# Operands from PSUM, a later addition of y, a later norm and another order of transfers in a decoder layer

## The edit

The second softplus moves ahead of the scans, its exponential held in PSUM and its last sum behind scan 0. TensorE copies the VectorE pieces of groups 1 to 4 into PSUM by a product with the identity (`bring`), and VectorE subtracts from there; the two pieces of group 5 become one instruction. y is copied and added in the fourth quarter of the next step, not the third. The norm of the first batch is applied behind the last scan and the last statistics, ahead of the values' low part. Both turns of the first tile's keys are issued ahead of the four B loads of the second batch.

```diff
--- before.py
+++ after.py
@@ -135,7 +135,6 @@
 
         def two_tiles(t, k):
             return t[:, k:k + 2, :].rearrange("p k n -> p (k n)").bitcast(fp32)
-        sp_e = [spt[:, 0:HW], two_tiles(Vc[1], 0)]
         sp_l = [spt[:, HW:2 * HW], x1_all[:, HW:2 * HW]]
         sp_r = [two_tiles(Vc[1], 2), two_tiles(Vc[1], 4)]
         sp_u = [two_tiles(Vc[0], 4), two_tiles(Vc[0], 6)]
@@ -172,7 +171,8 @@
         SR = pb("SR", 6)
         PS = [SR[:, 0:1024], SR[:, 1024:2048]]
         PTT = SR[:, 2048:3072]
-        PO, PG = pb("PO", 1), pb("PG", 1)
+        POG = pb("POG", 2)
+        PO, PG = POG[:, 0:512], POG[:, 512:1024]
 
         def ring(n):
 
@@ -181,6 +181,8 @@
         kvp = [PS[0][:, 0:512], PS[0][:, 512:1024], PO[:, :], PG[:, :]]
 
         scn = [PS[0], PS[1]]
+
+        sp_e = [spt[:, 0:HW], POG[:, :]]
         kvb = [PO[:, :], PG[:, :], PTT[:, 0:512], PTT[:, 0:512]]
         yp = [PTT[:, 512 + 256 * k:768 + 256 * k].rearrange("p (t n) -> p t n", t=2) for k in range(2)]
         dtp = [[PS[0][:, c * SX:(c + 1) * SX] for c in range(HC)],
@@ -192,7 +194,7 @@
 
         S = {n: sem(n) for n in (
             "ld_wx", "ld_small", "ld_be", "const_ready", "xp_mm", "xp_sb", "bc_out", "dtl_mm", "sp_abs",
-            "sp_exp", "sp_ln", "sp_diff", "sp_max", "sp_inv", "sp_v", "A_exp", "A_ready", "qkw_ready", "split_v", "split_p", "dt_ready",
+            "sp_exp", "sp_ln", "sp_diff", "sp_max", "sp_inv", "sp_v", "A_exp", "A_ready", "qkw_ready", "split_v", "split_p", "st_mm", "dt_ready",
             "split_hi_v", "split_hi_a", "split_hi_p",
             "zc_ready", "y_ev", "xd_ready", "u_ready", "dA_ready", "dBx_ready", "h_ready", "g_ready", "pair_added", "y_mm",
             "r_ev", "kv_mm", "k_sq", "rk_tmp", "k_r", "k_hi", "k_lo", "v_hi", "v_lo",
@@ -267,12 +269,10 @@
                 sp.wait_ge(S["g_ready"], NCH * (HC - 1) + c + 1)
                 c_chunk(1, c)
 
-            next_b(0)
             turn_k(0, 0)
-            next_b(1)
             turn_k(0, 1)
-            next_b(2)
-            next_b(3)
+            for c in range(NCH):
+                next_b(c)
             turn_k(1, 0)
             next_c(0)
             turn_k(1, 1)
@@ -540,8 +540,7 @@
             sp_abs(0)
             sp_logs(0)
             sp_abs(1)
-            for c in range(HC):
-                act.activation(dt_s[:, HC + c, :], dtp[1][c], ACT.Relu, bias=dtb_s[:, c:c + 1]).then_inc(S["sp_max"], 1)
+            sp_logs(1)
             act.wait_ge(S["A_ready"], 1)
             act.wait_ge(S["zc_ready"], 1)
 
@@ -620,8 +619,10 @@
                 if at == 3 and 0 <= r < CT:
                     ctx_v_high(r, 1)
 
+            exps(0, 0)
+            for c in range(HC):
+                act.activation(dt_s[:, HC + c, :], dtp[1][c], ACT.Relu, bias=dtb_s[:, c:c + 1]).then_inc(S["sp_max"], 1)
             act.wait_ge(S["qkw_ready"], 2)
-            exps(0, 0)
             for Q in range(QUARTERS):
                 j, c = divmod(Q, NCH)
                 ctx_k_high(Q)
@@ -629,14 +630,12 @@
                     exps((Q + 1) // NCH, (Q + 1) % NCH)
                 if Q < 4:
                     split_high(Q + 1)
-                if Q == 4:
-                    sp_logs(1)
                 if Q == 8:
                     split_high(5)
                 if c == 2:
-                    if j:
-                        y_evac(j - 1)
                     x_skip(j)
+                if c == 3 and j:
+                    y_evac(j - 1)
                 ctx_kv(Q)
             y_evac(STEPS - 1)
             ctx_kv(QUARTERS)
@@ -762,9 +761,12 @@
                     dve.wait_ge(pc_ld[g], 16)
                     dve.tensor_copy(pc[0][:, at, :], stg[g][:, k, :]).then_inc(S["split_hi_v"], 1)
                     dve.wait_ge(S["split_hi_v"], k + 1)
-                else:
-                    dve.wait_ge(S["split_hi_a"], at - GRP_LD + 1)
-                dve.tensor_tensor(pc[1][:, at, :], stg[g][:, k, :], pc[0][:, at, :], ALU.subtract).then_inc(S["split_v"], 1)
+                    dve.tensor_tensor(pc[1][:, at, :], stg[g][:, k, :], pc[0][:, at, :], ALU.subtract)\
+                        .then_inc(S["split_v"], 1)
+                    return
+                dve.wait_ge(S["split_hi_a"], at - GRP_LD + 1)
+                dve.wait_ge(S["st_mm"], 2 * (g - 1) + k + 1)
+                dve.tensor_tensor(pc[1][:, at, :], ptb[k], pc[0][:, at, :], ALU.subtract).then_inc(S["split_v"], 1)
 
             dve.wait_ge(S["ld_small"], 16 * N_SMALL)
             dve.tensor_tensor(qkw[:, :], qkw[:, :], knw_s[:, :], ALU.mult).then_inc(S["qkw_ready"], 1)
@@ -773,6 +775,12 @@
                 split(i, 0)
                 split(i, 1)
 
+            def both_splits(g):
+                at = g * GRP_LD
+                dve.wait_ge(S["split_hi_a"], at - GRP_LD + 2)
+                dve.tensor_tensor(pc[1][:, at:at + 2, :], stg[g][:, 0:2, :], pc[0][:, at:at + 2, :], ALU.subtract)\
+                    .then_inc(S["split_v"], 2)
+
             splits(0)
             dve.wait_ge(S["A_exp"], 1)
             dve.tensor_scalar(A_s[:, :], A_s[:, :], -1.0, None, ALU.mult).then_inc(S["A_ready"], 1)
@@ -781,9 +789,12 @@
             def sp_error(b):
 
                 dve.wait_ge(S["sp_exp"], b + 1)
+                if b:
+                    dve.wait_ge(S["sp_ln"], b + 1)
+                d = (sp_u, sp_e)[b][b]
                 dve.tensor_scalar(sp_u[b], sp_e[b], 1.0, None, ALU.add).then_inc(S["sp_v"], 1)
                 dve.wait_ge(S["sp_v"], 3 * b + 1)
-                dve.scalar_tensor_tensor(sp_u[b], sp_u[b], -1.0, sp_e[b], ALU.add, ALU.subtract).then_inc(S["sp_diff"], 1)
+                dve.scalar_tensor_tensor(d, sp_u[b], -1.0, sp_e[b], ALU.add, ALU.subtract).then_inc(S["sp_diff"], 1)
 
             def sp_positive(b):
                 dve.wait_ge(S["sp_abs"], HC * (b + 1))
@@ -791,21 +802,26 @@
                     dve.tensor_scalar(dt_s[:, HC * b + c, :], dtp[b][c], dtb_s[:, c:c + 1], 0.0, ALU.add, ALU.max)\
                         .then_inc(S["sp_max"], 1)
 
-            def sp_sum(b):
-                r, l, u = sp_r[b], sp_l[b], sp_u[b]
-                d = flat(dt_s[:, HC * b:HC * b + HC, :])
+            def sp_correct(b):
+                r, l, u = sp_r[b], sp_l[b], (sp_u, sp_e)[b][b]
                 dve.wait_ge(S["sp_diff"], b + 1)
                 dve.wait_ge(S["sp_inv"], b + 1)
                 dve.tensor_tensor(u, u, r, ALU.mult).then_inc(S["sp_v"], 1)
                 dve.wait_ge(S["sp_v"], 3 * b + 2)
-                dve.tensor_tensor(l, l, u, ALU.subtract).then_inc(S["sp_v"], 1)
+                dve.tensor_tensor((l, u)[b], l, u, ALU.subtract).then_inc(S["sp_v"], 1)
+
+            def sp_sum(b):
+                d = flat(dt_s[:, HC * b:HC * b + HC, :])
                 dve.wait_ge(S["sp_v"], 3 * b + 3)
                 dve.wait_ge(S["sp_max"], HC * (b + 1))
-                dve.tensor_tensor(d, d, l, ALU.add).then_inc(S["dt_ready"], 1)
+                dve.tensor_tensor(d, d, (sp_l, sp_e)[b][b], ALU.add).then_inc(S["dt_ready"], 1)
 
             sp_positive(0)
             sp_error(0)
+            sp_correct(0)
             sp_sum(0)
+            sp_error(1)
+            sp_correct(1)
 
             def k_low(j, blk, bank):
                 dve.wait_ge(S["k_hi"], 2 * j + blk + 1)
@@ -874,8 +890,6 @@
                 r, at = divmod(Q - KV_FROM - 2, 4)
                 if 0 <= r < CT:
                     if at == 0:
-                        if r == 0:
-                            dve.wait_ge(S["sp_diff"], NB)
                         ctx_v_low(r, 0)
                     if at == 1:
                         k_low(r, 0, kvb[0])
@@ -886,27 +900,24 @@
             for Q in range(QUARTERS):
                 j, c = divmod(Q, NCH)
                 scan(j, c)
+                if Q == 0:
+                    sp_sum(1)
                 if Q < 4:
                     splits(Q + 1)
-                if Q == 5:
-                    sp_error(1)
-                if Q == 6:
-                    sp_sum(1)
                 if Q == 9:
-                    splits(5)
-                if c == 2 and j:
+                    both_splits(5)
+                if c == 3 and j:
                     y_add(j - 1)
                 ctx_lows(Q)
                 if Q == 22:
                     dve.wait_ge(S["r_ev"], HC + 1)
                     stats(0)
-                if Q == 26:
-                    apply_norm(0)
             y_add(STEPS - 1)
             dve.wait_ge(S["r_ev"], NB * HC + 1)
             stats(1)
+            apply_norm(0)
+            apply_norm(1)
             ctx_v_low(CT - 1, 0)
-            apply_norm(1)
             k_low(CT - 1, 0, kvb[0])
             k_low(CT - 1, 1, kvb[1])
             ctx_v_low(CT - 1, 1)
@@ -1134,12 +1145,25 @@
                 pe.wait_ge(S["split_v"], 2 * n)
                 pe.wait_ge(S["split_p"], 2 * n)
 
+            def bring(g):
+
+                for k in range(2):
+                    pe.wait_ge(pc_ld[g], 16)
+                    if g > 1:
```

(10 more changed lines are left out.)

## What the kernel has to compute

```python
A = -exp(A_log); xp = x @ x_proj_w.T                     # x: (2, 256, 512), 16 states
dt = softplus(xp[..., :16] @ dt_proj_w.T + dt_proj_b)    # log(1 + exp(v))
dA = exp(dt[..., None] * A); dBx = dt[..., None] * B[:, :, None, :] * x[..., None]
h = dA_t * h + dBx_t;  y_t = einsum('bdn,bn->bd', h, C_t) # scan over 256 positions
x = layernorm(x + y + D * x)
k = rms_norm(kv @ Wk); v = kv @ Wv                       # kv: context rows, then x
```

## Baseline

| what | value |
|---|---|
| time, median of 3 runs | 852.76 us (851.45 to 852.76) |
| profiled execution: its own time, its span | 856.87 us, 855.0 us |
| PE, DVE, ACT, POOL busy, share of the span | 86%, 73%, 55%, 47% |
| 24 to 76 us (52 us): DVE, POOL, ACT busy | 49.3, 51.5, 32.6 us |
| 110 to 190 us (80 us): PE, DVE, ACT, POOL busy | 65.7, 72.2, 51.6, 65.7 us |
| 212 to 290 us (78 us): PE, DVE busy | 71.4, 30.6 us |
| wait of ACT L555 (dA) for DVE L839 (the product with C), 24 to 212 us | 46.8 us |
| wait of PE L1100 (context blocks) for DVE L813 (keys, low part), 24 to 212 us | 33.0 us |
| wait of DVE L829 (addition of y) for ACT L587 (copy of y), 24 to 212 us | 12.2 us |

### One profiled run, no edit

One profiled execution on the slowest core, in us unless ns is written; L12 is line 12 of the kernel. 1 busy time (PEld: TensorE's weight loads), 2 busy tenths in 40 slices (PEclk: granted clock), 3 DMA queues, 4 the chain that ended last, 5 costly groups with the idle time before them and its releaser, 6 DMA issues.

```text
span 855.0 us, 15360 instructions
## 1 busy us (share of the span) xinstructions
PE 738.3 (86%) x5432; PEld 452.8 (53%) x5432; DVE 625.5 (73%) x998; ACT 474.3 (55%) x1054; POOL 403.4 (47%) x347
## 2 busy tenths in 40 slices
PE   5164588878799899999999979999999999889995
PEld 2041344444444566676676656666665766644442
DVE  4899689899333688687697767786776977548666
ACT  4663566655355677567476555574675765323222
POOL 2996868883141253423354144144234535047771
PEclk7586888999999999999999989999999999999998
DMA  7700353211423689779688587697686976902211
GB/s 245 307 0 1 93 129 65 29 31 26 123 49 62 187 130 190 141 139 165 125 172 148 104 156 140 107 174 155 126 171 120 172 156 119 213 24 76 98 49 49
DMA packets 246457, 101.91 MB, mean 119 GB/s; under 512 B 230048, under 2 KB 230112, under 8 KB 245488
## 3 DMA queue, kind: packets, MB, share of 16 engines
q1 hardware_dynamic: 244432, 100.76, 55.5%
q10 hardware_dynamic: 1952, 0.19, 0.2%
HBM read 43.18 MB, written 1.11 MB: 52 GB/s over the span
## 4 chain that ended last, share of the span: by engine, by line
PE 48%; DVE 23%; issue 11%; ACT 8%; POOL 7%; DMA 2%; SPq 0%; DVEq 0%; ACTq 0%; POOLq 0%
PE SR L1372 9%; PE PG L1231 8%; PE PO L1270 6%; DVE mx L953 6%; PE PG L1207 5%; PE SR L1246 4%; PE PO L1100 3%; DVE SR L836 3%; PE SR L1100 3%; POOL RB L395 2%; PE PG L1100 2%; PE SR L1249 2%; DVE RA L767 2%; PE PG L1217 2%; DVE RA L933 2%
## 5 line engine op out<-in xcount | busy, mean ns | idle before, releaser
L705 ACT ACTIVATE RB<-SR,negb,cq 128x768 f32<-128x768 f32 x128 | 126.9, 991 | 136.6 <-DVE negb L960 134.6
L473 POOL TENSOR_TENSOR cq<-ssq,half 128x4 f32<-128x4 f32 x32 | 32.5, 1014 | 269.9 <-DVE ssq L927 269.9
L414 POOL TENSOR_TENSOR RB<-RB 128x512 f16<-128x512 f32 x96 | 128.9, 1343 | 8.0
L953 DVE TENSOR_REDUCE mx<-SR 128x1 f32<-128x768 f32 x128 | 121.3, 948 | 5.9 <-PE SR L1249 5.9
L1246 PE MATMUL SR<-kTc,RA 128*128 (+1 forms) x384 | 105.6, 384 | 5.6 <-issue 4.7
L1270 PE MATMUL PO<-RA,RB 128*128 128x128 f16 x768 | 106.7, 221 | 0.0
L1270 PE MATMUL PO<-RA,Vc_hi 128*128 128x128 f16 x1024 | 94.0, 221 | 3.6 <-DVE RA L938 2.8
L412 POOL TENSOR_SCALAR RB<-RB 128x512 f16<-128x512 f32 x96 | 76.4, 796 | 23.6 <-PE SR L1372 15.5
L1372 PE MATMUL SR<-RB 128*128 128x512 f16 x384 | 85.0, 384 | 2.8 <-DVE RB L863 1.7
L1270 PEld LDWEIGHTS PO<-RA,Vc_hi 128*128 (+1 forms) x1024 | 74.4, 101 | 19.2 <-issue 3.3
L395 POOL TENSOR_TENSOR RB<-RB,Vc_lo 128x1024 f32<-128x1024 f32 x32 | 78.6, 2469 | 9.8 <-PE SR L1117 9.5
(11 more groups left out here) (163 smaller groups left out, 1346.4 us busy)
## 6 DMA issues: line engine op xcount, KB each, us to landing
RB<-wa SPq DMA_DIRECT2D x48, 256.0 KB, 4.2
RB<-wb SPq DMA_DIRECT2D x48, 256.0 KB, 4.0
RB<-scratch SPq DMA_DIRECT2D x16, 512.0 KB, 5.4
kTc<-pieces SPq DMA_DIRECT2D x4, 1024.0 KB, 8.8
RA<-be SPq DMA_DIRECT2D x1, 2048.0 KB, 7.9
RB<-xT SPq DMA_DIRECT2D x4, 256.0 KB, 4.3
Vc_hi<-pieces SPq DMA_DIRECT2D x1, 1024.0 KB, 17.7
RB<-pieces SPq DMA_DIRECT2D x1, 1024.0 KB, 19.6
```

The costliest lines, as they stand in the source:

```text
L414: last = pool.tensor_tensor(w[1][:, c, :], f[:, c, :], w[0][:, c, :], ALU.subtract)
L705: act.activation(Pb[s % RING], ring(ph + s)[0], ACT.Exp, scale=cq[:, h, t:t + 1], bias=negb[:, s:s + 1], accum_out=lsum[:, s:s + 1]).then_ ...
L953: dve.reduce_max(mx[:, s:s + 1], ring(ph + s)[0], AX.X).then_inc(S["mx_done"], 1)
```

## Forecast, written ahead of the run

Until the last scan at 209 us VectorE was taken as the bound, GpSimd and the key loop close behind. 10.9 + 9 + 8 + 5 + 3 - 6 - 2 = 28 us, hence 825 us, 8 times in 10 between 816 and 837.

## Measured

Change in run time: -3.3%.

| kernel | median, us | lowest to highest, us | ratio to the kernel before, 95% interval |
|---|---|---|---|
| before | 852.76 | 851.45 to 855.12 | 1 |
| changed | 825.39 | 824.50 to 826.41 | 0.9668 (0.9642 to 0.9695) |

The account below looks back on a forecast made before the run.

Parts of the forecast that it names:

- Pieces from PSUM save 10.9 us of VectorE: Groups 1 to 4 on VectorE: eight subtractions fall from 15.7 us to 5 with the float operand in PSUM; 10.9 us saved.
- The second softplus saves 9 us net: Between scans: 12.2 us leave; four passes run ahead of scan 0, which starts 1.6 us later, one behind; 9 us net.
- The wait of 8 us goes back to the order of two transfers: Before the second addition of y: the 8.05 us wait comes from a key turn behind a B load; turned ahead, nothing.
- A later addition of y saves 1 us in each of five steps: Later steps: waits of some 1.3 us at the addition of y mostly go a quarter later; 1 us in each of five.
- The norm saves 3 us and the longer end costs 2: First norm, 4.1 us in the chain, becomes about 1 us; eighth value block and transposes follow the norms, 2 us lost.
- VectorE waits some 6 us for the first keys' scale: GpSimd, full from 24 to 76 us, speeds up little, so VectorE waits for the first keys' scale, about 6 us lost.
- The rival by which GpSimd and the loop over the keys keep 20 us a step: Scan stage: old pace holds, savings become waiting, late start and longer end remain; 857 us, chance of slower 0.03.

## Afterwards

### Why the prediction was right

The forecast was 825 us, from a sum of 28 us; the kernel takes 825.39 us, 27.4 us less than before. The main cause is that VectorE's own program sets the length of the scan stage in the changed kernel (from 67 to 178.7 us it never waits), and that 27 us of work and 8.5 us of waiting left it: its stretch from the first to the last scan fell from 182.7 to 147.2 us. About half comes from the pieces and the second softplus (with the pieces back in SBUF, and the softplus back in SBUF and between the scans, the kernel took 841.74 us, 15.4 us more by the ratios), the other half from the order of the work and the one instruction of group 5 (that same kernel was still 13.0 us faster than the kernel before). Of the single parts the later copy and addition of y are worth most: with them alone put back the kernel took 836.46 us.

Point by point, with the step as it was forecast:

- Pieces from PSUM save 10.9 us of VectorE. They took 15.7 us and take 5.1. The "over 2 us each" of the forecast holds for three of the four pairs; one pair took 2.72 us. While GpSimd works, a subtraction with two operands in SBUF took 1.4 to 2.2 us on the average of a pair, with one in PSUM 0.68 us. The Trainium skill, "SBUF — State Buffer", section "Who interferes with whom", says that a VectorE instruction with two SBUF inputs contends with a GpSimd instruction that reads SBUF; the traces agree, with these numbers.
- The second softplus saves 9 us net. Its passes between the scans fell from 12.2 to 1.2 us and scan 0 moved from 26.3 to 27.0 us, 10.3 us net. VectorE's work ahead of them stood 0.8 us earlier in this trace, as transfers landed earlier; without that scan 0 would start 1.5 us later, near the 1.6 of the forecast. Three of the four passes ahead of it ran beside GpSimd's products, at 1.23 us each. How much is due to PSUM and how much to the earlier place is not shown.
- The wait of 8 us goes back to the order of two transfers, and with the turns ahead it costs nothing. It is gone, but the order alone is worth less: with only the two key turns behind the B loads again the kernel took 829.59 us, and VectorE waited 4.2 us. In the chain of the kernel before, the keys' high part, a quarter of dA and the copy of y still lay between the landing of the turn at 102.8 us and the addition at 105.96 us. So the later place of y may account for a part; no run put back both.
- A later addition of y saves 1 us in each of five steps. This term was too small. The waits after the 8 us one add up to 7.2 us in the trace of before, and all are gone: 4.2 us at the addition of y and 3.1 at the values' low part, which the forecast did not count. In the changed kernel the old place costs 9.7 us in the trace: 2.75 ahead of the eighth scan, which follows the first keys, about 2 in each of three steps, and 0.4 and 0.7 in two more. VectorE's own work fits into 17.4 us a step, while the loop over the keys, with the addition in it, took 19.2 and 19.5 us in two of those three.
- The norm saves 3 us and the longer end costs 2. The norm's 4.2 us left the scans, and the stretch behind the last scan grew by 3.8 us, where the two had been put at 1 us for the norm and 2 for the rest. The extra wait is that of TensorE, 5.05 us for the last values' low part (1.4 before), which now follows both norms. With the norm alone put back the kernel took 826.23 us, the same within the interval.
- VectorE waits some 6 us for the first keys' scale. It waits 6.8 us from 51 to 67 us, 4.0 of them for the keys.

That the forecast lies within 0.4 us of the result is in part luck. Measured in the two traces, the terms give 31 us, not 28: 2.2 us more for y, 1.3 more for the softplus and 1.1 of work without a term, against 0.3 less for the pieces, 0.6 less for the norm with the end, and 0.8 more waiting. The medians differ by only 27.4 us, as the traced execution of the kernel before was 4.1 us slower than its median. Nor do the terms tell what each part is worth by itself: with the pieces alone back in SBUF the kernel took 828.85 us, with the softplus alone put back 831.35 us, with both 841.74 us. Either of the two fits in large part into the waits for the first keys, and both do not. The rival by which GpSimd and the loop over the keys keep 20 us a step, and the kernel takes 857 us (its own terms, 1.6 and 2 us lost, give 856.4), did not come true: a step takes 17.4 us. With y put back three steps took 19.2 to 20.6 us.

### What to carry to other kernels

While GpSimd works in SBUF, price each VectorE pass by where its operands lie: 0.68 us from PSUM against 1.4 to 2.2 us for the same subtraction here, even with a copy by TensorE ahead of it (2.0 to 3.8 us for two pieces) where TensorE has idle time. Before a small instruction is placed, look at what stands behind it in that engine's order: the copy and the addition of y took 0.4 us each, and a place one quarter earlier cost 9.7 us in the trace, since a loop through four engines waited behind them. And undo two savings together before their sum is believed, as one wait can hide either: 2.2 and 4.6 us became 15.4.

### What the runs showed of the hardware that was not expected

TensorE's clock rose as well, which no term of the forecast held. Two windows of the kernel before and then of the changed kernel (us; busy us and instructions of PE, its weight loads, DVE, ACT and POOL; granted clock; DMA share; GB/s):

```profile
24.00:76.00 52.00, 19.67 (x84) 10.83 (x84) 49.30 (x28) 32.58 (x91) 51.53 (x27) 0.70 0.26 105
110.00:174.00 64.00, 54.06 (x284) 30.91 (x283) 56.50 (x65) 39.41 (x147) 50.08 (x28) 0.91 0.33 66
```

```profile
24.00:76.00 52.00, 37.99 (x151) 18.33 (x152) 44.80 (x42) 35.64 (x112) 49.66 (x30) 0.85 0.31 116
110.00:174.00 64.00, 51.92 (x294) 30.52 (x293) 63.52 (x75) 46.37 (x171) 54.89 (x33) 1.00 0.22 32
```

The clock went from 0.70 to 0.85 and from 0.91 to 1.00. In the first window TensorE also has its copies of the pieces; with the pieces alone back in SBUF the clock there was 0.73. The pair of key blocks in TensorE's timeline, before the change (first block):

```profile
107.48 4.72 PE L1100 MATMUL PO<-RA 128*128 128x512 f16 x12 [10.21 <-DVE RA L813]
```

in the changed kernel:

```profile
102.17 5.35 PE L1111 MATMUL POG<-RA 128*128 128x512 f16 x24 [1.73 <-DVE RA L829]
```

and with the copy and addition of y alone put back:

```profile
108.68 7.04 PE L1111 MATMUL POG<-RA 128*128 128x512 f16 x24 [3.28 <-DVE RA L829]
```

Before the change TensorE had idled 10.2 us, the first twelve products took 4.72 us and the next twelve some 2.6 us. In the changed kernel it idles 1.7 us and the 24 take 5.35 us, the pace of the upper level (2.4 GHz). With y put back it idles 3.3 us and the 24 take 7.04 us, which is 1.7 of the 2.1 us by which that step got longer. Part of what the later y brings is thus likely the clock; no run changes the clock alone.

A scalar operation on one tensor in SBUF was slower beside GpSimd as well: the norm's two instructions took 4.18 us among the scans, beside two of GpSimd's products, and 0.99 us behind them, where GpSimd had no such product to do. From PSUM the fast form is lost in turn: the first pass of the softplus took 0.69 us from SBUF with GpSimd idle and 1.22 us from PSUM. The Trainium skill, "VectorE: DVE Perf Modes", section "Why PSUM operands drop a tier", says that any operand in PSUM takes fp32 work down to the single rate; the two numbers agree.
